# A fused decoder kernel: burst sizes of side work in a first pass, and what a pair boundary runs on which engine

**Trace summary.** One profiled execution on the slowest core, in us unless ns is written; L12 is line 12 of the kernel. 1 busy time (PEld: TensorE's weight loads), 2 busy tenths in 40 slices (PEclk: granted clock), 3 DMA queues, 4 the chain that ended last, 5 costly groups with the idle time before them and its releaser, 6 DMA issues. The chain is left out here.

```text
span 1937.3 us, 40808 instructions
## 1 busy us (share of the span) xinstructions
PE 1805.5 (93%) x16285; PEld 949.8 (49%) x16285; DVE 1345.0 (69%) x2345; ACT 1116.3 (58%) x1665; POOL 967.1 (50%) x1021
## 2 busy tenths in 40 slices
PE   7989999989999999999999999999999898888898
PEld 3476888856665333333333333333333356666554
DVE  1353777775667998999999999999910255677622
ACT  2170566645623776777777677777777446565311
POOL 1010455559811887878788787877877410000000
PEclk9999999989999999999999999999999999899999
DMA  6002443466664111101110110110011063244000
GB/s 225 0 2 51 120 122 111 128 164 178 187 187 133 25 21 25 25 13 25 25 22 16 25 26 13 25 26 1 1 39 34 23 178 118 75 172 156 3 1 10
DMA packets 87355, 132.33 MB, mean 68 GB/s; under 512 B 9047, under 2 KB 70875, under 8 KB 86812
## 3 DMA queue, kind: packets, MB, share of 16 engines
q1 hardware_dynamic: 86316, 128.39, 24.2%
q10 hardware_dynamic: 864, 1.51, 0.3%
HBM read 89.78 MB, written 38.55 MB: 66 GB/s over the span
## 5 line engine op out<-in xcount | busy, mean ns | idle before, releaser
L1145 DVE TENSOR_REDUCE c_top<-c_ps 128x1 f32<-128x500 f32 x1344 | 828.3, 671 | 82.1 <-PE c_ps L891 40.7
L810 POOL TENSOR_SCALAR c_values<-c_values 125x896 f16<-125x896 f32 x768 | 719.8, 937 | 256.3 <-ACT c_values L1361 222.9
L1361 ACT ACTIVATE c_values<-c_ps 125x896 f32<-125x896 f32 x768 | 660.6, 915 | 241.4 <-PE c_ps L968 241.1
L980 PE MATMUL c_ps<-c_values,c_total 125*32 125x448 f32 x3072 | 370.4, 553 | 1.5 <-POOL c_values L810 1.5
L891 PE MATMUL c_ps<-kx,c_qx 64*128 64x500 f16 x1152 | 313.8, 383 | 15.5 <-DVE c_top L1145 7.8
L968 PE MATMUL c_ps<-c_qx,kx 64*125 64x448 f16 x1536 | 253.1, 362 | 5.3 <-ACT c_values L1361 4.6
L891 PEld LDWEIGHTS c_ps<-kx,c_qx 64*128 64x128 f16 x1152 | 82.3, 93 | 279.3 <-DVE c_top L1145 220.8
L831 PE MATMUL c_ps<-shared_w,c_rows 128*125 128x256 f32 x768 | 183.1, 381 | 0.0
L831 PEld LDWEIGHTS c_ps<-shared_w,c_rows 128*125 128x125 f32 x768 | 145.0, 189 | 24.0 <-issue 0.2
L985 PE MATMUL c_ps<-c_values 125*16 125x448 f16 x1536 | 144.0, 353 | 0.0
L968 PEld LDWEIGHTS c_ps<-c_qx,kx 64*125 64x125 f16 x1536 | 111.1, 135 | 60.1 <-ACT c_values L1361 25.7
(11 more groups left out here) (281 smaller groups left out, 2160.4 us busy)
## 6 DMA issues: line engine op xcount, KB each, us to landing
c_rows<-in_ctx_T SPq DMA_DIRECT2D x96, 250.0 KB, 3.3
kx<-k_parts SPq DMA_DIRECT2D x192, 93.8 KB, 3.6
v<-c_halves SPq DMA_DIRECT2D x48, 265.6 KB
c_v<-v SPq DMA_DIRECT2D x16, 796.9 KB
k_parts<-c_parts SPq DMA_DIRECT2D x48, 250.0 KB, 2.7
k_T<-c_kback SPq DMA_DIRECT2D x48, 250.0 KB, 5.3
c_kT<-k_T SPq DMA_DIRECT2D x16, 750.0 KB
f_wgu<-in_f_Wgu SPq DMA_DIRECT2D x2, 1408.0 KB, 17.2
```

Source lines behind the costliest of these rows:

```text
L810: nc.gpsimd.tensor_scalar(probs[:, n % SLOTS], expo[:, n % SLOTS], ROUND_AT, 1.0, ALU.add, ALU.mult).then_inc(s["rounded"], 1)
L980: nc.tensor.matmul(ps[32 * g:32 * g + 32, 3, 0:TOKENS], total[:], expo[:, n % SLOTS, g % 2, :], start=(at == 0), stop=False, skip_group_ch ...
L1145: nc.vector.tensor_reduce(top[:, pair % 2, tile, at:at + 1], ring(n)[:, 0:BLOCK], AX.X, ALU.max)\
L1361: nc.scalar.activation(expo[:, n % SLOTS], ps[0:KP, 4 + 2 * (n % 2):6 + 2 * (n % 2), 0:TOKENS], ACT.Exp, scale=UNSCALE, bias=LN255).then_i ...
```

**Timings so far.**

| what | before |
|---|---|
| time, median of 3 | 1949.62 us (1945.59 to 1950.49) |
| the profiled execution | 1939.06 us, its span 1937.3 us |
| busy, share of span | TensorE (PE) 93%, VectorE (DVE) 69%, ScalarE (ACT) 58%, GpSimd (POOL) 50% |
| first pass alone, 411 to 606 us | PE 189.75 of 195 us, DVE 131.03, DMA share 0.67 |
| pair boundaries (the `maxima` matmuls), 606.5 to 1408.1 us, eight of them | 114.5 us from one to the next (801.6 / 7) |

**Task.**

```python
# B=8, T=56 tokens, context 8 x 1500, D=256, 16 heads of 16
q = (x @ Wq + bq).reshape(1, B * N, H, hd)
kv = (cond @ Wkv + bkv).reshape(1, -1, 2, H, hd)       # all 12000 rows: every token attends to all
k, v = (kv[:, :, 0], kv[:, :, 1])
q = _fq_sym(q * scale, axis=-1); k = _fq_sym(k, axis=-1); v = _fq_sym(v, axis=2)
attn = jnp.einsum('bhqd,bhkd->bhqk', q, k)             # 448 x 12000 for each head
attn = jax.nn.softmax(attn.astype(jnp.float32), axis=-1)
attn = _fq_unsigned(attn, axis=-1)                     # rounded to 255 steps of the row's maximum
out = jnp.einsum('bhqk,bhkd->bhqd', attn, v)
...
k1 = at @ Wk.T + bk; v1 = at @ Wv.T + bv               # layer 1's, from the same context rows
```

**Modification.** In the first pass the order of a block becomes `FIRST_ORDER`, with a burst of four side halves behind both `pair` steps and one of three behind `one`, `mixed`, `one`; the ring has four banks there (bank 3, which the second pass needs, is used until then) and three afterwards. The side values get five buffers of a half each instead of two of two halves, each half stored by a transfer of its own. The rows of ones of the second key buffer are filled in three transfers of a third each (per side) during the projection, not at T = 8 of the first pass. At a pair boundary the cut takes five steps and writes contiguous parts; `place_maxima` and `take_fold` run on ScalarE, under a count of their own (`placed`), and ScalarE walks through `steps(T)` like the others. What is computed stays.

```diff
 PRODUCT_LAG = 2
-CUTS = 7
+CUTS = 5
+CUT_AFTER = 0, 1, 2, 2, 4
 CHUNKS = 4
 CHUNK = KEYS // CHUNKS
 CHUNK_LOADS = 6
...
 
 
 TIMES = (PAIRS + 1) * BLOCKS + LAG
-SIDE_FROM, SIDE_EARLY, SIDE_LATE, SIDE_EACH, SIDE_HALVES = 2, 42, 6, 2, 7
+SIDE_FROM, SIDE_EARLY, SIDE_LATE, SIDE_HALVES = 2, 42, 6, 7
 EARLY_PARTS = 4 * SIDE_EARLY
-K_SLOTS, V_SLOTS, ROW_SLOTS = 3, 2, 3
-SIDE_PLACES = ("pair", 0), ("one", 0), ("score", 3), ("one", 1)
+K_SLOTS, V_SLOTS, ROW_SLOTS = 3, 5, 3
+FIRST_PASS = BLOCKS + LAG
+SIDE_PLACES = {("pair", 2): 4, ("one", 1): 3}
+LATE_SIDE_PLACE = "pair", 0
+FIRST_ORDER = (("pair", 0), ("pair", 2), ("one", 0), ("mixed", 0), ("one", 1))
 ORDER = (("score", 0), ("score", 1), ("pair", 0), ("product", 0), ("one", 0), ("pair", 2), ("score", 2), ("score", 3),
          ("mixed", 0), ("product", 1), ("one", 1))
 
@@ -479,14 +484,17 @@
 
     scoring, again = T < PAIRS * BLOCKS, 0 <= second(T) < PAIRS * BLOCKS
     sides = side_halves(T)
-    for what, i in ORDER:
+    for what, i in FIRST_ORDER if T < FIRST_PASS else ORDER:
         if what in ("pair", "one", "mixed") and scoring or what in ("score", "product") and again:
             yield what, i
         if (what, i) == ("pair", 0) and T % BLOCKS == 1 and 0 < T // BLOCKS <= PAIRS:
             yield "maxima", T // BLOCKS - 1
-        for _ in range(SIDE_EACH):
-            if (what, i) in SIDE_PLACES and sides:
-                yield "side", sides.pop(0)
...
+    kind = {n: what[0] for what, n in place.items()}
+    kind.update({n + 1: "pair" for what, n in place.items() if what[0] == "pair"})
+    counts, done = [], {"taken": 0, "placed": 0}
+    for n in range(place["fold", PAIRS - 1] + 1):
+        by = "placed" if kind[n] in ("maxima", "fold") else "taken"
+        done[by] += 1
+        counts.append((by, done[by]))
+    return counts
+
+
+def ring_banks(place):
+
+    wide = min(n for what, n in place.items() if what[0] in ("pair", "one", "mixed") and what[1] >= FIRST_PASS)
+    banks, before, last = [], [], {}
+    for n in range(place["fold", PAIRS - 1] + 1):
+        banks.append(n % 4 if n < wide else n % 3)
+        before.append(last.get(banks[n]))
+        last[banks[n]] = n
+    return banks, before
 
 
...
-        row_parts = sb("c0_rowparts", [128, 2, 7, 3], F16)
+        row_parts = sb("c0_rowparts", [128, 2, 3, 8], F16)
...
-                rounds(sp, step, flush, {(0, 0): load_query_weights, (0, 5): store_queries, (1, 2): load_queries})
+                rounds(sp, step, flush, {(0, 0): load_query_weights, (0, 5): store_queries, (1, 2): load_queries,
+                                       **{(1, 3 + third): functools.partial(max_rows_of_ones, 1, third)
+                                          for third in range(3)}})
...
                         if T == 2 * c - 1:
                             sp.wait_ge(cs["stored"], (c + 1) * (UNITS // CHUNKS // 2) * 32)
                             load_keys(sp, k, 0, c)
-                    if T == 8:
-                        max_rows_of_ones(1)
...
-                            sp.dma_start(k.v1[m // HALF_UNITS][:, at:at + 2, :],
-                                         side_v[:, m % V_SLOTS].rearrange("p t h e -> p t (h e)"))\
-                                .then_inc(v_stored[m % V_SLOTS], 16)
+                            j, at = 2 * m + half, m % HALF_UNITS * 2 + half
+                            sp.dma_start(k.v1[m // HALF_UNITS][:, at, :],
+                                         side_v[:, j % V_SLOTS].rearrange("p h e -> p (h e)"))\
+                                .then_inc(v_stored[j % V_SLOTS], 16)
...
             def _(pool):
@@ -876,8 +913,9 @@
 
 
...
-                pe.wait_ge(s["kx_ones"], 32)
+                pe.wait_ge(s["kx_ones"], 2 * 2 * 3 * 16)
...
                     if T == BLOCKS + LAG:
@@ -1152,27 +1191,20 @@
 
                 def cut_maxima(pair, step):
 
+                    parts = row_parts[:, pair % 2, :, 0:7]
                     if step > 0:
-                        dve.wait_ge(s["link"], 6 * pair + step)
+                        dve.wait_ge(s["link"], (CUTS - 1) * pair + CUT_AFTER[step])
                     if step == 0:
                         last = nc.vector.tensor_reduce(row[:, 1, :], top[:, pair % 2], AX.X, ALU.max)
                     elif step == 1:
-                        last = nc.vector.tensor_scalar(row[:, 0, :], row[:, 1, :], -UNSCALE, None, ALU.mult)
-                    elif step % 2 == 0:
-                        last = nc.vector.tensor_copy(row_parts[:, pair % 2, :, step // 2 - 1],
-                                                     row[:, step // 2 - 1, :])
+                        last = nc.vector.tensor_scalar(parts[:, 0, :], row[:, 1, :], -UNSCALE, None, ALU.mult)
+                    elif step < 4:
+                        last = nc.vector.scalar_tensor_tensor(row[:, 0, :] if step == 2 else parts[:, 1, :],
+                                                              row[:, 1, :], -UNSCALE, parts[:, 0, :],
+                                                              ALU.mult, ALU.subtract)
                     else:
-                        last = nc.vector.tensor_tensor(row[:, step // 2, :], row[:, step // 2 - 1, :],
-                                                       row_parts[:, pair % 2, :, step // 2 - 1], ALU.subtract)
+                        last = nc.vector.tensor_tensor(parts[:, 2, :], row[:, 0, :], parts[:, 1, :], ALU.subtract)
                     last.then_inc(s["rows"] if step == CUTS - 1 else s["link"], 1)
-
-                def place_maxima(pair):
...
+                        if j >= V_SLOTS:
+                            dve.wait_ge(v_stored[j % V_SLOTS], (j // V_SLOTS) * 16)
                         last = nc.vector.tensor_tensor(
-                            side_v[:, m % V_SLOTS, half, :, 0:HD],
+                            side_v[:, j % V_SLOTS, :, 0:HD],
                             bank[0:KP, 0:D].rearrange("p (h e) -> p h e", e=HD),
                             side_bv[:].rearrange("p (h e) -> p h e", e=HD), ALU.add)
...
                         if at == 0 and T > 0 and what in ("pair", "one", "mixed"):
                             if cut == 0:
-                                dve.wait_ge(s["taken"], last_maximum(pair - 1) + 1)
-                            for _ in range(2 if what == "pair" else 1):
+                                dve.wait_ge(s["taken"], taken[last_maximum(pair - 1)][1])
+                            if cut < CUTS:
                                 cut_maxima(pair - 1, cut)
                                 cut += 1
...
+
+                def place_maxima(pair):
+                    n = place["maxima", pair]
+                    act.wait_ge(s["given"], n + 1)
+                    for a in range(2):
+                        at = slice(64 * a + MAX_ROW, 64 * a + MAX_ROW + 3)
+                        last = nc.scalar.activation(qx[at, pair, :], ring(n)[at, 0:TOKENS], ACT.Copy)
+                    last.then_inc(s["placed"], 1)
+
+                def take_fold(pair):
+                    n = place["fold", pair]
+                    act.wait_ge(s["given"], n + 1)
+                    nc.scalar.activation(out[:, pair].rearrange("p t a e -> p (t a e)"),
+                                         ring(n)[0:TP, 0:TT * 2 * wide], ACT.Copy).then_inc(s["placed"], 1)
 
                 def take_groups(pair):
...
-                for n in range(PAIRS * KT):
+                def exponentials(n):
                     act.wait_ge(s["scored2"], n + 1)
+                    if n == 0:
+                        act.wait_ge(cs["v_steps"], KT // V_STEP)
                     if n >= SLOTS:
...
-                        take_groups(n // KT - 1)
+
+                for T in range(TIMES):
+                    for what, i in steps(T):
+                        if what == "side" and i < EARLY_PARTS and i // 2 % 2 == 0:
+                            j = 2 * (i // 4) + i % 2
+                            if 0 <= j - KEYS_AHEAD < KT // V_STEP:
+                                value_steps(j - KEYS_AHEAD)
+                            take_side_keys(j)
+                        elif what == "maxima":
+                            place_maxima(i)
+                        elif what == "score":
+                            n = second(T) * TILES_PER_BLOCK + i
+                            exponentials(n)
+                            if n % KT == 3 and n > KT:
+                                take_groups(n // KT - 1)
+                        elif what == "fold":
+                            take_fold(i)
```

More of the change, by code:

```diff
@@ L1 @@
+import functools
 from contextlib import ExitStack
@@ L486, in steps @@
             yield "maxima", T // BLOCKS - 1
-        for _ in range(SIDE_EACH):
-            if (what, i) in SIDE_PLACES and sides:
-                yield "side", sides.pop(0)
+        if T < FIRST_PASS:
+            for _ in range(SIDE_PLACES.get((what, i), 0)):
+                if sides:
+                    yield "side", sides.pop(0)
```

(56 more changed lines are left out.)

47 lines of the change are left out of this document (17 added, 30 removed).

**Outcome.** New time over old: 0.9889, so faster.

The changed kernel takes 1923.85 us (median of 4, 1921.88 to 1927.57) beside 1947.61 us before (median of 4). The ratio is 0.9889, 95% interval 0.9857 to 0.9922: 21.6 us less, 15 to 28. The profiled execution took 1924.43 us, its span 1922.7 us.

What follows compares the result with a forecast made beforehand. TensorE was taken to bound the first pass and VectorE the pair boundaries. From 1949.6 us, 15 us (first pass) and 11 us (boundaries) came off: 1924 us, range 1908 to 1941.

Steps and rivals of the forecast that it cites:

- Breaks between side work and scores: First pass: two of four 0.64 us breaks a block go, 1.28 less 0.7 us, 14 us in 24 blocks.
- The ones fill: First pass near T = 8: moving the fill removes the stall, waiting and low clock together about 4 us.
- The feared cost in the projection: Projection: the moved ones fill may cost it a part of the 4 us gained near T = 8.
- The fourth bank: First pass: four score results stand at once; VectorE, with 131 us of work in 195, should follow.
- The pair boundary: Eight boundaries: copies off VectorE and two of seven cut steps gone, about 1.4 us each, 11 us.
- the shorter cut relieves TensorE: Pair boundary: TensorE waits 1.25 us for the cut, of whose seven steps two vanish.
- The granted clock of 0.78: Pair boundary: VectorE is the limit, 4.92 of 5 us busy; TensorE has 3.44 of 5 at clock 0.78.
- The values' stores: First pass, layer 1: twice the transfers, half-long rows; if TensorE waits 1.2 us more a block than saved, about 1968 us.

Runs made afterwards that it cites:

- first trace of before: Nothing changed: the kernel before, in its first profiled execution; 1939.06 us against a median of 1948.
- second trace of before: Nothing changed: the kernel before, traced again at the end of the experiments; 1943.84 us.

**Why the prediction was right.**

The forecast was 1924 us: 15 us from the first pass of the first pair (14 for fewer breaks, 4 for a stall, less a part of that in the projection) and 11 us from the pair boundaries. Measured were 1923.85 us, a ratio of 0.9889 (0.9857 to 0.9922). **The main cause of the gain is in the first pass, where the time between the same two marks fell from 198.1 to 184.0 us: the longer bursts of side work are 7.4 us of it (with the old bursts put back alone it took 191.4 us), and most of the rest is a stall at T = 8, where TensorE waited for context rows queued behind the fill of the ones, and which went with the early fill (with the fill put back alone it took 194.2 us). The second cause is the copies of the maxima, which moved to ScalarE and took 0.9 us off each pair interval.** With the boundary put back the first pass still took 183.7 us, and with the bursts put back the pair interval stayed short (113.06 us), so the two do not depend on each other.

The places and the mechanisms were right; the closeness of the total is partly luck. The bursts gave half of what was forecast, and the stall and small stretches that were not forecast gave more, so that the first pass came out near its 15 us. The boundaries gave 6.3 to 8.4 us (by the two traces of before) of their 11. And the 26 us were taken off 1949.6 us, where the kernel before later had a median of 1947.61: by the ratio the gain is 21.6 us, 15 to 28.

- **Breaks between side work and scores: right in mechanism, too large in sum.** The forecast was that two breaks fewer a block save 1.28 us less 0.7 us for the scores that still have to run, 0.6 us, 14 us in all. The breaks did fall by 0.63 us a block (2.77 to 2.14 us, gaps and score groups together). What it left out: a group of side loads right behind scores is about 0.1 us shorter than one behind other side loads, and two of four such groups went with the breaks, so that the weight loads of seven halves take 5.70 us and not 5.48. So a block went from 8.25 to 7.84 us, and three blocks of the new order run longer still (9.2, 8.5 and 8.2 us), the longest for a wait of 1.41 us for context rows. With the old bursts back and all else kept, the first pass took 191.4 us and not 184.0: the bursts are worth 7.4 us, half of the 14.
- **The ones fill: right in mechanism, too small.** The forecast was 4 us for one stall near T = 8. In the first trace of before the block of the stall took 13.4 us in place of 8.2, 5.2 us more; in the second the stall cost 5.7 us. The early fill was worth more in the new order: with the fill put back there alone the first pass took 194.2 us, 10.2 more. TensorE waited 5.27 us for the context rows queued behind the fill, and then worked for 8.7 us at a granted clock of 0.50, which cost it an estimated 4.3 us. The feared cost in the projection did not show: the first pass started between 407.5 and 410.5 us with the early fill (five traces) and at 408.5, 409.3 and 409.9 us without it. The Trainium skill, page "TensorE: Matmul & The Clock Gate", section "What's actually happening", says that the chip sets TensorE's clock by how busy it has lately been; the trace agrees, the fall came while TensorE stood (0.71 from 473 to 474 us, TensorE idle since 469.7).
- **Not seen: small stretches.** Apart from the stall, the first trace of before has blocks of 8.7, 8.9, 9.3, 8.4 and 8.6 us; VectorE waited 25.0 us there for stores of layer 1's values. With the new buffers and the fourth bank but the old bursts, every block but the first and last took 8.2 us. All that the change did besides the bursts took 198.1 (or 196.7 in a second trace) to 191.4 us. Value buffers, fourth bank and fill were not undone one by one in the old order, so how these 5.3 to 6.7 us split is open beyond the stall's 5.2 to 5.7. Nor do the traces separate the fill from the buffers in the stall itself: in both traces of before VectorE stood 7 us beside it for a store of the values.
- **The fourth bank: right.** The forecast held that VectorE would follow because it has 131 us of work in 195. That is true only with the bank: with three, TensorE waited for the first of four reductions (0.79 us in one block, 18.3 us in 21 waits over the pass), the first pass took 205.2 us, and the whole kernel, with the seven cut steps back too, 1953.16 us, slower than before. What the bank saves in the old order was not measured; without it the burst is a loss.
- **The pair boundary: right in mechanism, too large, and the two reasons not alike.** The forecast gave 1.4 us of each of eight boundaries to the copies leaving VectorE and to two cut steps fewer. Where no dip of the clock (a stretch of lower granted clock, worth 1.4 us) falls in it, a pair interval went from 113.8 to 112.8 us. The copies are nearly all of that: with them back on VectorE and the five steps kept it was 113.7 us, with the seven steps too 113.8 to 113.9 us. The seven steps back, with the copies left on ScalarE (and three banks in the first pass), gave 113.0 to 113.1 us, so the shorter cut is worth 0.1 to 0.2 us. The forecast's step that the shorter cut relieves TensorE hardly held: TensorE waits 1.24 us for the cut as before (1.25 us), and each step still sits behind queued reductions of 0.67 us. The granted clock of 0.78 that the forecast read behind a boundary belonged to that boundary alone: around the other turns between the first and the last it was 1.00, and in the second trace of before around all. Nor did the gain come through the clock: with the copies on VectorE TensorE was busy 4.07 us of five behind the cut, with them on ScalarE 4.99 us, both at a granted clock of 1.00.
- **The values' stores: the danger did not come, a small cost beside them did.** Half as long rows and twice as many transfers were the forecast's way to a slower end. The packets of the sync queue rose from 86,316 to 92,684, the DMA share of the first pass only from 0.67 to 0.69, and VectorE's wait for these stores fell from 25.0 to 1.7 us, with one of five buffers and a store of its own for each half (and no stall: with the fill put back it was 6.2 us, 4.9 of them there). What grew is the time that a load of context rows takes to land, from 4.2 to 7.1 us (median), and TensorE's weight loads waited 3.3 us in six places for such rows. With the old bursts and the same stores they waited 0.4 us, so this belongs to the long bursts and not to the stores alone.

The sum in the first pair of traces: 0.9 us at the start of the first pass (where traces differ by 3 us, whatever the kernel), 14.1 us in it, 8.4 us in seven intervals, of which 1.4 us are a dip of the clock in the trace of before, 23.4 us at the last boundary. By the second trace of before the first pass gives 12.7 us and the intervals 6.3 us. The medians are 23.8 us apart, 21.6 us by the ratio.

**What to carry to other kernels.**

When two kinds of matmul alternate on TensorE, read the gap at each switch and count the switches; the longer runs paid here only with as many banks as results of the other kind now stand at once, so price the bank with the burst. A bulk fill that nobody needs soon belongs in a stage whose loads have slack: on the queue of the critical loads it costs its delay, and then again what the clock loses behind the wait. At a stage boundary move the last link to the engine that idles there; to shorten a chain whose links each wait behind queued work of the same engine brought little here (0.1 to 0.2 us of 1.0). When intervals repeat, compare them one by one: a mean of seven hid this under dips of the clock.

**What was not expected of the hardware.**

- The ones fill is 2 x 16 rows of 1,000-byte pieces, and it took the DMA share to 0.89 while the bytes fell to 147 GB/s from about 195 just ahead of it; a load of 250 KB queued behind it took 3.75 us to issue.
- A wait of 5.27 us cost 9.5 us in the blocks (14.5 + 10.8 - 2 x 7.9), nearly as much again through the clock as by itself: the granted clock was 0.50 for 8.7 us of TensorE's work behind it. In the kernel before, a wait of 3.28 us was followed by a granted clock of 0.66 for 5 us, and one of 2.83 us by no fall at all.
- Eight value weight loads took 1.59 us behind scores and 1.69 us behind key loads, four 0.72 and 0.83 us.
- One kernel's last 400 us, in code that was not touched, took 411.4 and 418.3 us in two traces of it, at a granted clock of 0.97 and 0.95: a single pair of traces cannot say what a change does to the whole.
